# Graph attention and routed experts on one core: scores shifted by a bound from the weights, node rows stored block by block

## The edit

The scores of the sources are raised by a bound, 16.05 times the norm of the score column of the weights, per head, in place of being lowered by their least value; the bound is known as soon as the weights are. So each block of node rows is shifted and stored on its own while later blocks are still projected. The schedule, formerly built after the projection, is cut into three pieces that VectorE works on between blocks 2, 3, 4 and 5, and its flags and lists are stored before the last three blocks of rows. The router's small weights are loaded after the last rows. The product that sets the first sums is cut into seven: the first block's stays ahead of the steps, the others run in steps 1 to 6.

```diff
+SCORE_BOUND = 16.05 ** 2
...
+            def store_rows(b):
+                sp.wait_ge(shifted_set, b + 1)
+                sp.dma_start(node_rows[b * BN:(b + 1) * BN, :].rearrange("(t p) c -> p t c", p=P),
+                             acc[:, b * BW * ROW:(b + 1) * BW * ROW].rearrange("p (t c) -> p t c", c=ROW)).then_inc(node_rows_out, 16)
+
             for b in range(2, NB):
                 sp.wait_ge(p1_xn, BW * (b - 1))
                 load_x(sp, b, y[b % 2], x_in[b % 2])
-
+                if b >= 3:
+                    store_rows(b - 3)
+
+            sp.wait_ge(sched_set, 1)
+            with nc.allow_non_contiguous_dma(reason="one word per step"):
+                sp.dma_start(step_lists.rearrange("(l p) -> p l", p=P), made).then_inc(windows_out, 16)
+            for q in range(CHUNKS):
+                for h in range(HEADS):
+                    sp.dma_start(flag_rows[q * P:(q + 1) * P, :, h, :],
+                                 change[:, q * GE:(q + 1) * GE].rearrange("p (j e) -> p j e", j=TILES)).then_inc(flags_out, 16)
+            store_rows(NB - 3)
+            sp.wait_ge(windows_out, 16)
+            sp.dma_start(lists[0:1, :], step_lists.unsqueeze(0)).then_inc(windows_in, 16)
+            store_rows(NB - 2)
+            store_rows(NB - 1)
...
-            sp.wait_ge(shifted_set, 1)
-            for b in range(NB):
-                sp.dma_start(node_rows[b * BN:(b + 1) * BN, :].rearrange("(t p) c -> p t c", p=P),
-                             acc[:, b * BW * ROW:(b + 1) * BW * ROW].rearrange("p (t c) -> p t c", c=ROW)).then_inc(node_rows_out, 16)
-
-            sp.wait_ge(sched_set, 1)
-            for q in range(CHUNKS):
-                for h in range(HEADS):
-                    sp.dma_start(flag_rows[q * P:(q + 1) * P, :, h, :],
-                                 change[:, q * GE:(q + 1) * GE].rearrange("p (j e) -> p j e", j=TILES)).then_inc(flags_out, 16)
-            with nc.allow_non_contiguous_dma(reason="one word per step"):
-                sp.dma_start(step_lists.rearrange("(l p) -> p l", p=P), made).then_inc(windows_out, 16)
-            sp.wait_ge(windows_out, 16)
-            sp.dma_start(lists[0:1, :], step_lists.unsqueeze(0)).then_inc(windows_in, 16)
...
+                        if b == 0:
+                            act.wait_ge(bound_in, 1)
+                            act.activation(least[:, 12:16], least[:, 8:12], ACT.Sqrt, scale=SCORE_BOUND).then_inc(bound_set, 1)
...
+                if type(it) is int and k == BW + 1:
+                    act.wait_ge(acc_set, NB - 1)
...
+                    for kk in range(2):
+                        pe.matmul(bank[6][:, 8:8 + HEADS], ones, least[:, kk * HEADS:(kk + 1) * HEADS], start=(kk == 0), stop=(kk == 1))
...
-            pe.wait_ge(least_turn, 1)
-            pe.transpose(bank[6][0:HEADS, 0:P], least[:, 0:HEADS], ident[:, :]).then_inc(least_ps, 1)
-            pe.wait_ge(least_row, 1)
-            pe.matmul(bank[7][:, 0:HEADS], ones[0:HEADS, :], least[0:HEADS, 8:12], start=True, stop=True).then_inc(least_ps, 1)
...
+            for kk in range(2):
+                o = kk * (ROW + HEADS)
+                to_score = waug[:, o:o + ROW].rearrange("p (h c) -> p h c", c=HC)[:, :, HEAD_DIM:HC]
+                link(dve.tensor_tensor(least[:, kk * HEADS:(kk + 1) * HEADS].unsqueeze(2), to_score, to_score, ALU.mult))
...
+            dve.tensor_copy(least[:, 8:12], bank[6][:, 8:8 + HEADS]).then_inc(bound_in, 1)
...
-            for b in range(1, NB):
-                p1_norm(b)
-                p1_apply(b)
+            def schedule_first():
...
+                for q in range(CHUNKS):
+                    link(dve.tensor_scalar(rel_q[:, q * GE:(q + 1) * GE], dst_i[:, q * GE:(q + 1) * GE], neg_w[:, q:q + 1], None, ALU.add))
+
+            def schedule_changes():
+                rel3 = rel_q.rearrange("p (q e) -> p q e", e=GE)
+                chg3 = change[:, 0:CHUNKS * GE].rearrange("p (q e) -> p q e", e=GE)
+                link(dve.memset(chg3[:, :, 0:1], 0.0))
+                link(dve.tensor_tensor(chg3[:, :, 1:GE], rel3[:, :, 1:GE], rel3[:, :, 0:GE - 1], ALU.not_equal))
+
+            def schedule_ends():
+                end3 = end_q.rearrange("p (r e) -> p r e", e=P)
+                chr3 = change[:, 0:CHUNKS * GE].rearrange("p (r e) -> p r e", e=P)
+                link(dve.tensor_copy(end3[:, :, 0:P - 1], chr3[:, :, 1:P]))
+                link(dve.memset(end3[:, :, P - 1:P], 1.0))
+                link(dve.tensor_single_scalar(change[:, 0:CHUNKS * GE], change[:, 0:CHUNKS * GE], -BIG, ALU.mult))
+                dve.memset(small[:, 63:64], 0.0).then_inc(sched_set, 1)
...
-            dve.wait_ge(p1_acc, NW)
-            dve.wait_ge(p1_ad, NW)
-            dve.tensor_reduce(least[:, 0:HEADS].unsqueeze(2), score_all.rearrange("p t h -> p h t"), AX.X, ALU.min).then_inc(least_turn, 1)
-            dve.wait_ge(least_ps, 1)
-            link(dve.tensor_reduce(least[0:HEADS, 4:5], bank[6][0:HEADS, 0:P], AX.X, ALU.min))
-            dve.tensor_scalar(least[0:HEADS, 8:12], ident[0:HEADS, 0:HEADS], least[0:HEADS, 4:5], None, ALU.mult).then_inc(least_row, 1)
-            dve.wait_ge(least_ps, 2)
-            link(dve.tensor_copy(least[:, 12:16], bank[7][:, 0:HEADS]))
-            least_w = least[:, 12:16].unsqueeze(1).to_broadcast([P, NW, HEADS])
-            link(dve.tensor_tensor(score_all, score_all, least_w, ALU.subtract))
-            dve.memset(small[:, 60:61], 0.0).then_inc(shifted_set, 1)
-            link(dve.tensor_tensor(st_all[:, :, 4:8], st_all[:, :, 4:8], least_w, ALU.add))
+
+            def shift_scores(b):
+
+                of = slice(b * BW, (b + 1) * BW)
+                bound = least[:, 12:16].unsqueeze(1).to_broadcast([P, BW, HEADS])
+                dve.wait_ge(bound_set, 1)
+                dve.wait_ge(p1_acc, (b + 1) * BW)
+                dve.wait_ge(p1_ad, (b + 1) * BW)
+                link(dve.tensor_tensor(score_all[:, of, :], score_all[:, of, :], bound, ALU.add))
+                dve.tensor_tensor(st_all[:, of, 4:8], st_all[:, of, 4:8], bound, ALU.subtract).then_inc(shifted_set, 1)
+
+            for b in range(1, NB):
+                p1_norm(b)
+                if b >= 2:
+                    shift_scores(b - 2)
+                p1_apply(b)
+                if b == 2:
+                    schedule_first()
+                if b == 3:
+                    schedule_changes()
+                if b == 4:
+                    schedule_ends()
+            shift_scores(NB - 2)
+            shift_scores(NB - 1)
+            dve.wait_ge(shifted_set, NB)
...
-            link(dve.tensor_tensor(parts_all[:, :, 0:HEAD_DIM], parts_all[:, :, 0:HEAD_DIM],
-                                   self_ps.unsqueeze(2).to_broadcast([P, NW * HEADS, HEAD_DIM]), ALU.mult))
+
+            def init_sums(b):
+                rows = slice(b * BW * HEADS, (b + 1) * BW * HEADS)
+                return dve.tensor_tensor(parts_all[:, rows, 0:HEAD_DIM], parts_all[:, rows, 0:HEAD_DIM],
+                                         parts_all[:, rows, HEAD_DIM:HC].to_broadcast([P, BW * HEADS, HEAD_DIM]), ALU.mult)
+
+            link(init_sums(0))
...
+                if type(it) is int and 1 <= k < NB:
+                    init_sums(k).then_inc(acc_set, 1)
+                    dve.wait_ge(acc_set, k)
```

More of the change, by code:

```diff
@@ L555, in gnn_moe_program @@
         p1_xt_ps, p1_xt, p1_h, p1_acc, p1_ad = (sem(f"p1_{n}") for n in ("xt_ps", "xt", "h", "acc", "ad"))
-        least_turn, least_ps, least_row = sem("least_turn"), sem("least_ps"), sem("least_row")
+        bound_in, bound_set, acc_set = sem("bound_in"), sem("bound_set"), sem("acc_set")
         shifted_set, self_fall, self_weight = sem("shifted_set"), sem("self_fall"), sem("self_weight")
@@ L1490, in _ @@
             dve.tensor_copy(src_f[0:rest, full:full + P], src_i[0:rest, full:full + P]).then_inc(src_rows_set, 1)
-            for b in range(1, NB):
-                p1_norm(b)
-                p1_apply(b)
+            def schedule_first():
+                dve.wait_ge(group_rows_in, 16 * CHUNKS)
+                dst_q = dst_i.rearrange("p (q e) -> p q e", e=GE)
+                link(dve.tensor_single_scalar(first_w, dst_q[:, :, 0:1].rearrange("p q o -> p (q o)"), 7, ALU.arith_shift_right))
+                link(dve.tensor_copy(win_f, first_w))
+                link(dve.tensor_tensor(win_f, win_f, step_no, ALU.add))
+                link(dve.tensor_tensor(win_f, win_f, counts[:, :, 1:2].rearrange("p q o -> p (q o)"), ALU.subtract))
+                link(dve.tensor_single_scalar(neg_w, win_f, -float(P), ALU.mult))
+                link(dve.tensor_single_scalar(win_i, win_f, float(NW - 1), ALU.min))
+                link(dve.tensor_scalar(begin_i, cum, -1.0, 4.0, ALU.add, ALU.mult))
+                link(dve.tensor_single_scalar(slot_i, counts[:, :, 0:1].rearrange("p q o -> p (q o)"), -1.0, ALU.add))
+                link(dve.tensor_single_scalar(slot_i, slot_i, SLOTS - 1, ALU.bitwise_and))
```

(3 more changed lines are left out.)

## The program it belongs to

```
# N = 6250 nodes, 200000 edges sorted by dst (more edges at low dst), 4 heads of 64
h = (layernorm(x) @ W).reshape(N, 4, 64)
alpha_s = einsum('nhc,hc->nh', h, att_src)
alpha_d = einsum('nhc,hc->nh', h, att_dst)
e = leaky_relu(alpha_s[src] + alpha_d[dst], 0.2)      # with a loop from each node to itself
ex = exp(e - segment_max(e, dst)[dst])
alpha = ex / (segment_sum(ex, dst)[dst] + 1e-16)
x = x + segment_sum(h[src] * alpha, dst) + bias
x = x + top2_of_6_experts(layernorm(x))               # router, three 256x256 layers per expert
```

## The kernel as it stood

| | |
|---|---|
| median of 3 runs | 2585.33 us (2579.84 to 2590.06) |
| the profiled execution | 2591.1 us, span 2589.3 us, mean granted clock 0.904 |
| busy | PE 2062.9, PEld 1580.7, DVE 1712.9, ACT 1040.7, POOL 1781.6 us |
| gather L808, busy | 1484.9 us in 1568 instructions |
| first columns staged for a step (L931) | at 152.90 us |
| store of node rows, one transfer | 910 KB, 10.2 us from issue to landing (median of 7) |
| store of flags, one transfer | 512 KB, 8.1 us from issue to landing (median of 8) |

### Profiler output for the unedited kernel

The page is one execution under the profiler, slowest core; times in us unless marked ns, Lnnn a source line. Parts: engine busy times, 40 slices in busy tenths (PEclk is TensorE's granted clock), DMA queues, the critical chain, the costliest instruction groups (busy, mean ns, idle before and its releaser), DMA issues. The chain is left out here.

```text
span 2589.3 us, 63698 instructions
## 1 busy us (share of the span) xinstructions
PE 2062.9 (80%) x16848; PEld 1580.7 (61%) x16849; DVE 1712.9 (66%) x5628; ACT 1040.7 (40%) x3235; POOL 1781.6 (69%) x1823
## 2 busy tenths in 40 slices
PE   5547777777777888888888888888888886988994
PEld 4435555555555665666566666666666675777873
DVE  5556556566666666767777777777888887775331
ACT  3532233333333333333343344344555553554442
POOL 1067777777777777777777777777777566676754
PEclk9768888788888988998999999999999997999997
DMA  5574444344433444444444444444444346555653
GB/s 162 163 200 108 110 109 108 108 109 109 109 108 108 109 109 108 109 109 109 109 108 109 109 109 109 109 109 109 110 117 115 86 116 203 115 128 111 121 88 52
DMA packets 163840, 298.00 MB, mean 115 GB/s; under 512 B 40896, under 2 KB 102558, under 8 KB 163680
## 3 DMA queue, kind: packets, MB, share of 16 engines
q0 software_dynamic: 96384, 238.69, 36.7%
q1 hardware_dynamic: 53760, 52.01, 6.8%
q10 hardware_dynamic: 13568, 5.85, 0.8%
HBM read 250.47 MB, written 47.53 MB: 115 GB/s over the span
## 5 line engine op out<-in xcount | busy, mean ns | idle before, releaser
L808 POOL DMA_INDIRECT arena<-node_rows,column_data x1568 | 1484.9, 947 | 540.4 <-issue 474.0
L1260 PE MATMUL bank<-arena 128*128 128x260 f32 x3904 | 1061.0, 419 | 2.3 <-DVE arena L1831 2.2
L1260 PEld LDWEIGHTS bank<-arena 128*128 128x128 f32 x3904 | 785.6, 210 | 207.1 <-DVE arena L1831 88.7
L1831 DVE SCALAR_TENSOR_TENSOR arena<-bank,arena 128x512 f32<-128x512 f32 x976 | 664.0, 682 | 1.4 <-issue 1.4
L1798 DVE TENSOR_TENSOR_SCAN scan_ring<-flag_ring,bank 32x128 f32<-32x128 f32 x244 | 99.1, 406 | 444.3 <-PE bank L1311 440.3
L1043 ACT ACTIVATE arena<-bank 128x1024 bf16<-128x1024 bf16 x244 | 249.9, 1024 | 219.3 <-PE bank L1285 219.3
L1786 DVE TENSOR_TENSOR arena<-bank,col_ring 128x512 f32<-128x512 f32 x488 | 325.6, 667 | 16.2 <-ACT col_ring L931 16.2
L1036 ACT ACTIVATE acc<-acc,keep x976 | 260.5, 338 | 175.1 <-DVE acc L1872 102.0
L944 ACT ACTIVATE score_ring<-arena 128x32 f32 x244 | 63.0, 258 | 572.8 <-SPq L666 464.4
L1285 PE MATMUL bank<-ident_b,arena 128*128 128x128 bf16 x1952 | 210.9, 237 | 82.5 <-DVE arena L1786 78.9
L841 POOL DMA_INDIRECT out_dram<-arena x108 | 176.3, 1633 | 136.5 <-DMA out_dram<-arena 61.9
(11 more groups left out here) (280 smaller groups left out, 2123.4 us busy)
## 6 DMA issues: line engine op xcount, KB each, us to landing
arena<-node_rows,column_data POOLq DMA_INDIRECT x1568
arena<-slot_rows SPq DMA_DIRECT2D x54, 260.0 KB, 3.0
node_rows<-acc SPq DMA_DIRECT2D x7, 910.0 KB, 10.2
arena<-in_x SPq DMA_DIRECT2D x7, 768.0 KB, 4.8
out_dram<-acc SPq DMA_DIRECT2D x7, 768.0 KB
ew<-in_L_ffn_expert_w SPq DMA_DIRECT2D x18, 256.0 KB
flag_rows<-ew SPq DMA_DIRECT2D x8, 512.0 KB, 8.1
flag_ring<-flag_rows ACTq DMA_DIRECT2D x244, 16.0 KB
```

Source lines behind the costliest of these rows:

```text
L808: pool.indirect_dma_start(raw(g % SLOTS)[:, j * ROW:(j + 1) * ROW], None, node_rows, bass.IndirectOffsetOnAxis(ap=idx_tab[:, g * TILES + j ...
L1260: last = pe.matmul(bank[6 + v % 2][:, 0:ROW], onehot32(v)[:, j * P:(j + 1) * P], weighted(v)[:, j * ROW:(j + 1) * ROW], start=(j == 0), st ...
L1831: dve.scalar_tensor_tensor(parts[:, q, 0:HEAD_DIM], weight[:, q, :].to_broadcast([P, 2 * HEADS, HEAD_DIM]), CAP, rows[:, q, 0:HEAD_DIM], A ...
```

## Forecast, written ahead of the run

GpSimd's gathers were taken to set the pace in the first 2.1 ms. An earlier gather start (17.4 us) plus vanished early stalls (6.5 us) gave 23.9 us, from 2585.3 to 2561.4 us; predicted 2561 us, range 2551 to 2573 us.

## Timing with the edit

The edit hardly moved the run time (-0.27%).

The changed kernel took 2579.76 us (median of 20 runs, 2573.68 to 2589.13) against 2586.34 us for the kernel before in the same comparison: ratio 0.9973, 95% interval 0.9963 to 0.9982. That is 6.6 us by the medians, where 24 us had been forecast. The profiled execution took 2583.76 us, span 2582.0 us, at a granted clock of 0.900 against 0.904.

The account below looks back on a forecast made before the run.

Parts of the forecast that it names:

- That the gather sets the time: In the first 2.1 ms GpSimd's 1568 gathers set the pace, so time follows the gather's start and early stalls.
- Start of the gather: After the projection: last store of node rows begins near 101.5 us, gather starts near 106.5 us, 17.4 us earlier.
- The product cut into seven: The 13.22 us product for the first sums: six of seven pieces run inside steps that have room while the gather leads.
- Early stalls: Gather's slot waits: 5.33 us before the fifth group and a smaller one behind it, about 6.5 us together, should vanish.
- The way to end slower: Schedule pieces and 3.1 us stores lengthen six block turns by 5 us each, about 2591 us; slower by over 0.5%: 0.03.

## Afterwards

### Why the prediction was wrong

The forecast was 2561 us, 24 us less than before; measured were 2579.8 us, 6.6 us less by the medians. The direction was right, and the gain was missed by 17 us.

The main cause of the small gain: the change starts the gather earlier, as it should, but takes most of the head start away again in three places. The eight stores of flags went ahead of the last three blocks of node rows, so that the gather led by 10.4 us at its start and not by 17.4. The product for the first sums, cut into seven, read both inputs from SBUF and held gathers up by 8.6 us. And a wait of 5.06 us for a free slot was left, as the queue that reports free slots was busy with loads. With all three mended (the weights of the first sums read from PSUM, the expert loads spread over the groups, three of the eight flag stores put behind the last node rows) the kernel took 2564.0 us, 23.1 us under the kernel before in the same comparison. Alone, the three edits took 5.7, 0.6 and 5.1 us off the changed kernel's median, together 15.7; the 4.3 us above the sum are within what medians of six runs leave open, and nothing was tried on them.

- **That the gather sets the time: right.** The forecast took each microsecond of the gather's start for a microsecond of the end. With the flag stores partly behind the node rows the gather started 5.0 us earlier than in the changed kernel and the time fell by 5.1 us; with all three edits the gather led the kernel before by 24.9 us near its end, and the time was 23.1 us shorter. Between, the lead was not simply carried along: with the expert loads spread it shrank by some 4 us over the long middle and came back in shorter slot waits near the end, for a reason that no run shows.
- **Start of the gather: mis-sized, 10.4 us in place of 17.4.** The forecast placed the last store of node rows near 101.5 us, landing 4 to 6 us later. The scores of the last block were indeed shifted by 101.7 us. But SyncE issues in the order of its program, and the eight flag stores, put ahead of the last three blocks, held it for 20.12 us, from 80.2 to 100.4 us. Four blocks of node rows were stored ahead of the last block's scores, not six. The last store was issued by 104.95 us and the gather started 8.6 us after that, where the forecast allowed 4 to 6 us and named no row for it. In the kernel before the same eight flag stores, behind the node rows, had held the queue for 18.49 us; the sum put them at nothing. With five of them ahead of the last two blocks and three behind, the last store was issued by 102.34 us and the gather began 6.2 us later, at 108.6 us. With the other two edits as well it began at 106.6 us, but those 2 us were there at 35 us already, before any of the edits had run, so they are a difference between executions.
- **The product cut into seven: taken as free, it was not.** The forecast asked only whether VectorE has room in the steps. It has, but the new form reads its weights from SBUF instead of PSUM, and with both inputs in SBUF it keeps GpSimd's gather from finishing. Between 113 and 206 us six gathers lasted 1.70 to 2.76 us in place of 0.95, 8.6 us in all; the total busy time of the gathers rose by 9.0 us. With the weights from PSUM it fell back to 1485.7 us, and the kernel took 2574.1 us, 5.7 us less. The reverse holds too: the kernel before, with only this operand moved to SBUF, has one gather of 13.96 us under the 13.22 us product, and its last slot wait ended 9.5 us later (one run of each: 2593.0 against 2585.9 us). This is as the Trainium skill has it, in SBUF — State Buffer, Who interferes with whom: a VectorE instruction with two inputs in SBUF contends with a GpSimd instruction that reads SBUF, and one with a single SBUF input outside the two-port modes does not. The gather reads its row numbers from SBUF, and the trace agrees with both halves, 13.96 and 0.98 us.
- **Early stalls: forecast to vanish (6.5 us), only 1.8 us did.** The kernel before waited 5.33 us for a slot before the fifth group and 1.81 us before the sixth, 6.5 us beyond the usual issue gaps of 0.30 us; the changed one does not wait before the fifth and waits 5.06 us before the sixth, 4.8 us beyond the gap. The steps were early enough this time: their first columns were staged at 125.1 us, where the kernel before had 152.9. What was late was SyncE, which passes on the free slots: from 161.5 to 171.9 us it was issuing 12 expert loads and the two of x, and the group started 1.13 us after the last of them. So it was in the kernel before (loads until 179.36 us, sixth group at 180.50), which points to the same cause for the second of its two stalls, one that an earlier start of the steps does not remove. With the loads spread over the later groups, the wait was gone from the trace (sixth group at 167.0 in place of 173.0 us). That edit alone took 2579.2 us, so its own worth in time is not shown: one product then held up a gather where it had fallen into the wait, and the gathers of that kernel start every 1.253 us in place of 1.250, for a reason not shown.
- **The way to end slower, longer block turns: did not happen.** The turn of a block stayed at 9.2 to 9.3 us, with up to 3.6 us of schedule work and one store in it.

The account closes on the trace. The lead is 10.4 us at the first gather. The vanished wait before the fifth group adds 5.0 us net of the issue gap, and three long gathers take 4.7: 10.7 us. Before the sixth group 1.5 us of waiting is gone and 4.8 us is new: 7.5 us. Three more long gathers, 3.9 us, leave 3.6 us, and it is 4.8 us at the last slot wait, since waits and other long gathers differ a little on the way. The ends of the profiled executions are 7.3 us apart. The 2.5 us between are less than what single executions differ by: from the last slot wait to the end the kernel before took 474.1 us, and 466.4 us in the execution in which only that one operand was moved.

### What to carry to other kernels

When one engine's issues set the pace, price every moved instruction by what it does to that engine, not only by whether its own engine has room: look at where each operand lies before and after, since a product moved from PSUM to SBUF operands cost 8.6 us of gathers here while its own duration stayed the same. A queue is issued in the order of the program, so a transfer that gates others belongs ahead of bulk that nobody waits for yet, and a queue that also passes on signals should get its bulk in pieces. A wait that a change is meant to remove may have a second cause behind the first: check what else the releasing engine is doing at that time.

### What the runs showed of the hardware

A GpSimd indirect transfer that is issued while VectorE runs a `tensor_tensor` with both f32 inputs in SBUF does not slow down in proportion: it is held until the VectorE instruction has ended, and ends 0.8 us later (0.85 us after the 13.22 us product, a gather of 13.96 us; 2.26 and 2.55 us for gathers under products of 2.0 us; 1.94 us under the bias addition of 1.22 us). A gather that has already begun is not held: in the changed kernel one began at 180.51 us, the product at 180.62, and the gather took 0.95 us; the next, issued during the product, took 1.70. With the second input in PSUM it is not touched (0.95 to 0.98 us). VectorE's instruction took the same 13.22 us in both forms, so its own row gives no hint of it.

Eight stores of flags, 512 KB each, kept SyncE's queue issuing for 20.12 us, 2.5 us each. A block of node rows, 910 KB, was issued in 0.37 us ahead of them and in 1.77 us right behind them. So the time to issue a transfer depends on what was issued before it, and not on its own size alone; what sets it is not shown.
